# A four-layer graph network on one core: softmaxes over four graphs of two layers, layer 3 on two banks at the end, a pipeline four steps longer

**Profiler page.** The page is one execution under the profiler, slowest core; times in us unless marked ns, Lnnn a source line. Parts: engine busy times, 40 slices in busy tenths (PEclk is TensorE's granted clock), DMA queues, the critical chain, the costliest instruction groups (busy, mean ns, idle before and its releaser), DMA issues. The chain is left out here.

```text
span 554.6 us, 15210 instructions
## 1 busy us (share of the span) xinstructions
PE 536.1 (97%) x4309; PEld 394.0 (71%) x4309; DVE 485.3 (88%) x2348; ACT 435.5 (79%) x1228; POOL 342.9 (62%) x570
## 2 busy tenths in 40 slices
PE   8999999999999999999999999999999999999972
PEld 3556777777777777777777777777777777777651
DVE  5888988998898899889889988898998889888984
ACT  5588887777787888788788888888888888787745
POOL 2677776656565656656565665656565665666645
PEclk9899999999999999999999999999999999999996
DMA  8623020020002121021212102121210000000013
GB/s 326 258 92 95 4 97 1 14 84 2 2 1 78 58 78 35 25 79 59 77 59 71 51 16 78 59 77 59 77 29 36 16 22 20 22 21 21 20 41 132
DMA packets 17416, 33.13 MB, mean 60 GB/s; under 512 B 1715, under 2 KB 10166, under 8 KB 17334
## 3 DMA queue, kind: packets, MB, share of 16 engines
q1 hardware_dynamic: 17046, 31.63, 17.4%
q10 hardware_dynamic: 288, 0.52, 0.3%
HBM read 23.76 MB, written 8.39 MB: 58 GB/s over the span
## 5 line engine op out<-in xcount | busy, mean ns | idle before, releaser
L844 PE MATMUL bank<-w_hi,xt 128*128 128x256 f16 (+3 forms) x1792 | 391.1, 296 | 3.2 <-DVE x L621 1.6
L844 PE MATMUL bank<-w_lo,xt 128*128 128x256 f16 (+3 forms) x896 | 262.1, 296 | 0.0
L844 PEld LDWEIGHTS bank<-w_hi,xt 128*128 128x128 f16 x1792 | 172.6, 99 | 69.6 <-issue 3.7
L422 POOL TENSOR_TENSOR rstd<-veps,minus_half 128x4 f32<-128x4 f32 x78 | 92.6, 1187 | 88.5 <-DVE veps L756 78.3
L437 POOL TENSOR_TENSOR x<-x,s 128x256 f32<-128x256 f32 x64 | 53.3, 833 | 108.8 <-ACT s L481 108.8
L844 PEld LDWEIGHTS bank<-w_lo,xt 128*128 128x128 f16 x896 | 87.7, 98 | 26.9 <-issue 0.3
L607 DVE BATCH_NORM_STATS2 bst<-x 128x6 f32<-128x256 f32 x256 | 101.1, 410 | 1.5 <-POOL x L437 1.1
L621 DVE SCALAR_TENSOR_TENSOR x<-bank,pcol,x 128x256 f32<-128x256 f32 x128 | 60.8, 479 | 1.0 <-PE bank L844 0.9
L469 ACT ACTIVATE s<-bank 128x512 f32<-128x512 f32 x64 | 38.2, 597 | 24.4 <-PE bank L844 20.1
L542 ACT ACTIVATE y<-bank 128x256 f32<-128x256 f32 x64 | 24.6, 384 | 37.9 <-PE bank L844 37.8
L431 POOL TENSOR_TENSOR s<-s,bias 128x256 f32<-128x256 f32 x64 | 46.7, 729 | 0.0
(11 more groups left out here) (123 smaller groups left out, 1160.9 us busy)
## 6 DMA issues: line engine op xcount, KB each, us to landing
x<-in_x SPq DMA_DIRECT2D x16, 512.0 KB, 4.8
out_x<-x SPq DMA_DIRECT2D x32, 256.0 KB, 2.3
xt_f<-in_x_t SPq DMA_DIRECT2D x15, 512.0 KB, 4.4
adj<-in_adj_t SPq DMA_DIRECT2D x16, 256.0 KB, 4.4
x<-in_w ACTq DMA_DIRECT2D x2, 256.0 KB, 4.4
xt_f<-in_x_t SPq DMA_DIRECT2D x2, 256.0 KB, 4.4
adj<-in_w1a SPq DMA_DIRECT2D x1, 512.0 KB, 6.1
adj<-in_wqk SPq DMA_DIRECT2D x1, 512.0 KB, 8.3
```

The costliest lines, as they stand in the source:

```text
L422: gp.tensor_tensor(rstd[:, 1:5, t], veps[:, 1:5, t], minus_half[:], ALU.pow).then_inc(rstd_done, 1)
L844: m = mm(dst, left(a), right(b), start=first and n == 0, stop=last and n == 2, skip_group_check=True)
```

**Timings so far.**

- timed runs, median (lowest to highest): 557.85 us (556.61 to 558.07)
- the profiled execution, its time and its span: 556.51 us, 554.6 us
- PE busy: 536.1 us, 97%
- DVE busy: 485.3 us, 88%
- ACT busy: 435.5 us, 79%
- POOL busy: 342.9 us, 62%
- mean granted clock of PE: 0.989 of full speed

**Reference program.**

```python
def _L2_gnn_ref(X, adj, mask, Wqk, Wv):
    q, k = jnp.split(X @ Wqk, 2, axis=-1)
    v = X @ Wv
    agg = jnp.einsum('bij,bjd->bid', adj, k * mask[:, :, None])
    w = inv_scale * mask * jnp.einsum('bid,bid->bi', q, agg)
    return jax.nn.softmax(w, axis=1)[:, :, None] * v

def _L3_gnn_ref(x, adj_matrix, W_qk, W_v):
    q, k = jnp.split(jnp.einsum('bnd,ed->bne', x, W_qk), 2, axis=-1)
    v = jnp.einsum('bnd,ed->bne', x, W_v)
    scores = jnp.einsum('bnd,bmd->bnm', q, k) * inv_scale
    w = jax.nn.softmax(jnp.sum(scores * adj_matrix, axis=-1, keepdims=True), axis=1)
    return w * v

x = _layernorm(x + _L0_gnn_ref(x, adj, L0_gnn_W), axis=-1)
x = _layernorm(x + _L1_gnn_ref(x, adj, ...), axis=-1)
x = _layernorm(x + _L2_gnn_ref(x, adj, nodemask, L2_gnn_Wqk, L2_gnn_Wv), axis=-1)
x = _layernorm(x + _L3_gnn_ref(x, adj, L3_gnn_W_qk, L3_gnn_W_v), axis=-1)
```

**Change tried.** Steady part: a set of logits covers four graphs of layer 2 and four of layer 3 (columns 0 to 3 and 4 to 7), and softmaxes run in every fourth step (10, 14, ... 66), then every second one (68 to 76): 20 sets in place of 34. The four added steps: V2 and GATE2 come two steps later, layer 3's turn, L3 and DOT3 two, GATE3, STAT3 and OUT four; xt2 and xt3 have seven buffers in place of five. End: from graph 55 on, every other graph uses b_xw0 in place of b_l3 for layer 3; the v of the last six graphs goes to b_mix and b_y1, in turns; the reciprocal roots of the last four norms are taken in two pairs; the last graph is normalised by DVE, not ACT, and stored by a DMA of its own. Besides this, many instructions take another place within their step on all engines (for instance the maximum of a set and k's f16 parts move from the start of step s+1 to the end of step s, and layer 1's turn from the start of a step to the end of the one ahead).

```diff
-V2 = 8
-GATE2 = 9
-TURN3 = 10
-L3 = 10
-DOT3 = 11
-GATE3 = 13
-STAT3 = 14
-OUT = 19
+V2 = 10
+GATE2 = 11
+TURN3 = 12
+L3 = 12
+DOT3 = 13
+GATE3 = 17
+STAT3 = 18
+OUT = 23
...
-NSET = (G + DOT3) // 2 + 1
+SETS = [*range(DOT2 + 3, G + DOT2 - 4, 4), *range(G + DOT2 - 3, G + DOT3, 2)]
+NSET = len(SETS)
...
+LATE = G - 9
+OWN_V3 = G - 6
...
 def set_at(s):
-    return s // 2 if (s - DOT2) % 2 and DOT2 < s < G + DOT3 else None
+    return SETS.index(s) if s in SETS else None

 def set_of(n, g):
-    return (g // 2 * 2 + 1 + (DOT2 if n == 2 else DOT3)) // 2
+    return min(k for k in range(NSET) if SETS[k] >= g + (DOT2 if n == 2 else DOT3))
+
+def share_of(n, g):
+    return (n - 2) * 4 + (SETS[set_of(n, g)] - g - (DOT2 if n == 2 else DOT3))
+
+def l3_waits(g):
+    return g if g < LATE else g - 1
+
+def norms_at(s):
+    k = G + STAT3 - 1 - s
+    return () if k in (1, 3) else (col(s) - 1, col(s)) if k in (0, 2) else (col(s),)
...
+        def l3(g):
+            return b_xw0 if g >= LATE and (g - LATE) % 2 == 0 else b_l3
+        def v3(g):
+            return b_gate[:, D:2 * D] if g < OWN_V3 else (b_mix if g % 2 else b_y1)[:, 0:D]
...
@@ gpsimd
-                    gp.tensor_tensor(rstd[:, 1:5, t], veps[:, 1:5, t], minus_half[:], ALU.pow).then_inc(rstd_done, 1)
+                    if len(norms_at(s - 3)) == 1:
+                        gp.tensor_tensor(rstd[:, 1:5, t], veps[:, 1:5, t], minus_half[:], ALU.pow).then_inc(rstd_done, 1)
+                    else:
+                        gp.tensor_tensor(rstd[:, 3, t - 1:t + 1], veps[:, 3, t - 1:t + 1], minus_half[:, 0:2], ALU.pow)\
+                            .then_inc(rstd_done, 2)
...
@@ scalar
-                    sc.activation(pexp[0:4, k % 2, :], b_ay[0:4, SOFT:SOFT + P], ACT.Exp, bias=nmax[:, k, :],
+                    sc.activation(pexp[0:8, k % 2, :], b_ay[0:8, SOFT:SOFT + P], ACT.Exp, bias=nmax[:, k, :],
                                   accum_out=psums[:, k, :]).then_inc(pexp_done, 1)
...
@@ tensor
                 if (g := at(s, TURN3)) is not None:
                     pe.wait_ge(res_done[2], g + 1)
-                    wait(pe, dot_done[3], g)
+                    wait(pe, dot_done[3], l3_waits(g))
+                    if g == LATE:
+                        pe.wait_ge(s0_done, G)
...
                 if (g := at(s, GATE3)) is not None:
-                    wait(pe, res_done[2], s - GATE2)
-                    wait(pe, res_done[3], g)
-                    times_x(b_gate[:, D:2 * D], lambda h, c: xt3[:, g % XT3, 2 * h + c, :], w3, P, P + D)\
+                    if g < OWN_V3:
+                        wait(pe, res_done[2], s - GATE2)
+                        wait(pe, res_done[3], g)
+                    else:
+                        pe.wait_ge(h1_done, G)
+                        pe.wait_ge(lk_done, G)
+                        pe.wait_ge(res_done[3], g - 1)
+                    times_x(v3(g), lambda h, c: xt3[:, g % XT3, 2 * h + c, :], w3, P, P + D)\
                         .then_inc(v_done[3], 1)
...
-                    mm(b_ay[:, SOFT + P:SOFT + P + 4], pexp[:, k % 2, :], pdiag[:, k % 2, :], start=True, stop=True)\
+                    mm(b_ay[:, SOFT + P:SOFT + P + 8], pexp[:, k % 2, :], pdiag[:, k % 2, :], start=True, stop=True)\
...
-                    turn(b_ay[0:4, SOFT:SOFT + P], logits[:, k, :], ident[:]).then_inc(logits_turned, 1)
+                    turn(b_ay[0:8, SOFT:SOFT + P], logits[:, k, :], ident[:]).then_inc(logits_turned, 1)
...
@@ vector
+                if at(s - 2, OUT) == G - 1:
+                    t = col(G - 1 + STAT[3])
+                    dve.wait_ge(nb3_done, G)
+                    v.tensor_scalar(x[:, G - 1, :], x[:, G - 1, :], rstd[:, ROW[3], t:t + 1], nb[:, 0, t:t + 1],
+                                    ALU.mult, ALU.add).then_inc(last_done, 1)
```

More of the change, by code:

```diff
@@ L72 @@
 SUM_QK2 = 2
-CENTRE_V2 = 3
-LO2 = 5
+CENTRE_V2 = 2
+LO2 = 3
 CENTRE3 = 4
-LO3 = 9
+LO3 = 10
 XTF = 4 * QUAD
 XT1 = 3
-XT2 = 5
-XT3 = 5
+XT2 = 7
+XT3 = 7
 NAT2 = 3
@@ L201, in gnn_stack @@
         junk3 = sb("junk3", [P, ATT])
-        logits = sb("logits", [P, NSET, 4])
-        nmax = sb("nmax", [4, NSET, 1])
+        logits = sb("logits", [P, NSET, 8])
+        nmax = sb("nmax", [8, NSET, 1])
         pexp = sb("pexp", [P, 2, P])
[L207 to L210, removed]
+        psums = sb("psums", [8, NSET, 1])
+        pinv = sb("pinv", [8, NSET, 1])
+        pdiag = sb("pdiag", [P, 2, 8])
+        pcol = sb("pcol", [P, NSET, 8])
         bst = sb("bst", [P, 4, 4, 6])
@@ L379, in _ @@
             for s in range(FIRST, LAST):
-                if (g := at(s, OUT)) is not None and g % 2:
+                if (g := at(s, OUT)) is not None and g % 2 and g < G - 1:
                     sp.wait_ge(out_done, g + 1)
@@ L392, in _ @@
                         load_xt((q + 3) * QUAD, (q + 4) * QUAD, xt_loaded[(q + 3) % 4])
-            sp.wait_ge(stored, 16 * (G // 2))
+            sp.wait_ge(out_done, G - 1)
+            sp.dma_start(out[G - 2], x[:, G - 2, :]).then_inc(stored, 16)
+            sp.wait_ge(last_done, 1)
+            sp.dma_start(out[G - 1], x[:, G - 1, :]).then_inc(stored, 16)
+            sp.wait_ge(stored, 16 * (G // 2 + 1))
         @block.gpsimd
@@ L412, in _ @@
             for s in range(FIRST, LAST):
[L413 to L417, removed]
+                if 0 <= s - 3 < G + STAT3 and norms_at(s - 3):
                     t = col(s - 3)
@@ L437, in _ @@
                     gp.tensor_tensor(x[:, g, :], x[:, g, :], s0[:, g % 2, 0:D], ALU.add).then_inc(res_done[0], 1)
[L438 to L445, removed]
+                if (g := at(s - 1, MIX1)) is not None:
+                    r = g % 2
+                    pool.wait_ge(ex_done, g + 1)
+                    wait(pool, ty_done, g - 1)
+                    gp.tensor_tensor(alpha[:, r, :], adj[:, g, :], ex[:, r, :], ALU.mult).then_inc(alpha_done, 1)
+                if (g := at(s - 2, RES1)) is not None:
+                    pool.wait_ge(hi2_done, g + 1)
+                    gp.tensor_tensor(nat2[:, g % NAT2, 1, :], x[:, g, :], nat2[:, g % NAT2, 0, :], ALU.subtract)\
+                        .then_inc(lo2_done, 1)
+                if (g := at(s - 4, STAT3)) is not None and norms_at(s - 4):
+                    pool.wait_ge(rstd_done, s - 3)
+                    for t in norms_at(s - 4):
+                        gp.tensor_scalar(nb[:, 0, t:t + 1], mv[:, 3, t, 0:1], rstd[:, 3, t:t + 1], -1.0,
+                                         ALU.mult, ALU.mult).then_inc(nb3_done, 1)
                 if s == CENTRE_QK2:
@@ L465, in _ @@
             for s in range(FIRST, LAST):
+                if s == HI1A:
+                    act.wait_ge(w1a_loaded, 16)
+                    sc.activation(w1[0][:, :, 0:2 * D], w1a_f, ACT.Copy, scale=SCALE).then_inc(w1a_hi, 1)
+                if (g := at(s + 1, HEAD)) is not None and g % 2 == 0:
+                    if g == 2:
+                        act.wait_ge(xt_half, 16)
+                    if g % QUAD == 0:
+                        act.wait_ge(xt_loaded[g // QUAD % 4], 16 * (g // QUAD // 4 + 1))
+                    wait(act, xw0_done, g - 2)
+                    sc.activation(xt0[:, g % 4:g % 4 + 2, 0, :],
+                                  xt_f[:, g % XTF:g % XTF + 2, :, :].rearrange("p g c n -> p g (c n)"), ACT.Copy,
+                                  scale=X_SCALE).then_inc(xt0_hi, 1)
+                if s == HEAD:
+                    for c in range(C):
+                        act.wait_ge(w0_loaded[c], 16)
+                        sc.activation(w0[0][:, c, :], w0_f[:, c, :], ACT.Copy, scale=SCALE).then_inc(w0_ready, 1)
+                if (g := at(s, HEAD)) is not None and g % 2 == 0:
+                    if g % QUAD == 0:
+                        act.wait_ge(a_loaded[g // QUAD % 4], 16 * (g // QUAD // 4 + 1))
+                    wait(act, ak_done, g + 2 - NA)
+                    sc.activation(a16[:, g % NA:g % NA + 2, 0, :], adj[:, g:g + 2, :], ACT.Copy, scale=A_SCALE)\
+                        .then_inc(a_hi, 1)
                 if (g := at(s, MIX1)) is not None:
@@ L473, in _ @@
                     sc.activation(ams[:, g % 2, 0, :], adj[:, g, :], ACT.Copy, scale=ms2[:, g:g + 1]).then_inc(ams_hi, 1)
+                if s == HI1B:
+                    act.wait_ge(w1b_loaded, 16)
+                    sc.activation(w1[0][:, :, 2 * D:3 * D], w1b_f, ACT.Copy, scale=SCALE).then_inc(w1b_hi, 1)
+                if (g := at(s - 1, L0)) is not None:
+                    act.wait_ge(h0_done, g + 1)
+                    sc.activation(s0[:, g % 2, 0:D], s0[:, g % 2, 0:D], ACT.Relu).then_inc(relu0_done, 1)
+                if (g := at(s, MIX1)) is not None:
+                    act.wait_ge(spread_done, g + 1)
+                    sc.activation(lk[:, g % 2, :], b_y1[:, D + 2:D + 2 + P], ACT.Prelu, bias=sj[:, g % 2, :],
+                                  alpha=SLOPE).then_inc(lk_done, 1)
+                if (g := at(s, TURN1)) is not None:
```

(152 more changed lines are left out.)

218 lines of the change are left out of this document (55 added, 163 removed).

**Effect.** Faster: a run takes 0.66% less time than it did.

| | before | after |
|---|---|---|
| timed runs, median | 557.28 us | 553.60 us |
| ratio of after to before | | 0.9934, 95% interval 0.9917 to 0.9951 |
| span of the profiled execution | 554.6 us | 551.7 us |
| PE, DVE, ACT, POOL busy | 536.1, 485.3, 435.5, 342.9 us | 533.9, 495.0, 435.8, 342.4 us |
| softmaxes (second turns) | 34 | 20 |

The change gained 0.66%, 3.7 us in the timed medians and 2.9 us in the two profiles. The four timed executions before the change lie 1.4 us apart (556.61, 556.70, 557.85, 558.07), and 18 executions taken with the first four experiments had a median of 556.55 us, 18 with the last two 556.64; against those the gain is 3.0 us, as in the profiles. The longest stretches answer to the earlier trace rows: busy time by stretch, after.

What follows compares the result with a forecast made beforehand. PE bounds the steady part, latency the drain. Gains of 3.5 (softmaxes), 1.5 (drain) and 0.5 us (end) make 5.5, less about 0.5 for a slower fill: 552.8 us predicted, range 549.3 to 558.3.

Steps and rivals of the forecast that it cites:

- the drain: Layer 3's last k products, bound by latency: longer pipeline and second bank together, 3.5 us later against 5 us earlier, 1.5 gained.
- 14 softmaxes fewer: Steady part, on PE: 34 sets become 20, each worth 0.25 us whatever its columns, 3.5 us less.
- work postponed out of the steady part: Some 5 us of PE work (V2, L3, V3 of the last graphs) moves into idle time of the drain.
- slower fill: Start of the kernel: about 0.5 us lost.
- step 63 to the k product of step 68: Stretch before layer 3's last steps: the prediction gave it no term.
- eight steps of layer 3 in place of six: Drain: with a second bank a step takes 3.1 to 3.3 us, about 26 us for 22.5.
- last k product to last norm: End chain of 9.5 us: earlier V3 and one root take perhaps 2 us off, four gates give 1.5 back, 0.5 gained.
- The other side: Layer 1's turn waits for ScalarE's copy, 0.1 us in each of 64 steps: 6.4 us, 560 us; slower given 0.15.

Runs made afterwards that it cites:

- the first four experiments: Changed kernel with sets of two; sets of two and old lags; one bank for layer 3; plain end: medians 558.67, 555.73, 557.85, 560.08 us.
- the last two: Changed kernel with layer 3's v in the shared bank to the end; with the last four norms' roots one by one: medians 555.82, 554.66 us.

**Why the prediction was right in its sum and wrong in its account of the drain.**

**The main cause.** The kernel became 0.66% faster (557.28 to 553.60 us; 2.9 us by the profiles) because TensorE, which is busy without a break through step 63, does 14 softmaxes fewer at 0.24 us each, and because the end was rebuilt so that the longer pipeline, which sets of four graphs need, does not eat that gain. With sets of two graphs put back into the changed kernel it took 558.67 us, where the kernel before took 556.55 us beside it. With the sets of four kept and the end left plain (one bank for layer 3, v in the shared bank, roots one by one) it took 560.08 us, also slower than before. With the rebuilt end and the new order within a step alone, at sets of two and the old lags, it took 555.73 us, 0.15% less than before. By the profiles this alone gains 1.4 us of the 2.9; the four more steps then cost 3.2 us and the sets of four bring 4.7 (in both figures 0.7 us is TensorE's lower clock in the trace between them). The new order within a step was never run by itself.

The terms of the forecast, in us, beside what the traces show. A step moves each graph on by one stage; step 63 is the last in which layer 0 has a graph, the k product is layer 3's product of the adjacency with k, and from the one of step 68 on a chain of waits sets the pace.

| term | forecast | measured |
|---|---|---|
| 14 softmaxes fewer | 3.5 | 3.5 |
| work postponed out of the steady part | 5 | 5.3 |
| slower fill | -0.5 | -0.6 |
| step 63 to the k product of step 68 | nothing | -0.8 |
| eight steps of layer 3 in place of six | -3.5 | -4.2 |
| last k product to last norm | 0.5 | -0.2 |
| sum | 5.0 | 3.0 |

**The softmaxes: right.** The forecast took 0.25 us a set from the distances of starts on TensorE and 14 sets, 3.5 us. Steps of 8.18 us with and 7.94 us without a softmax, in both traces, give 0.24 us, and eight columns cost what four did. Sets of two put back (14 more sets up to there) moved step 63 by 3.5 us.

**The postponed work: right in size.** The forecast had some 5 us of TensorE work leaving the steady part. Two kernels with sets of two that differ in the four steps alone are 5.3 us apart in step 63.

**The fill: right.** It was to be half a microsecond slower. The first product of layer 1 with alpha starts at 28.06 us before and 28.08 after; but a kernel with the new order at sets of two and the old lags falls 0.6 us behind over the fifth to the ninth of these products, and stays 0.6 us behind through step 63.

**The drain: the step that failed.** The forecast let the longer pipeline and the second bank together gain 1.5 us, 5 us earlier against 3.5 us later. The 5 us were real at step 63 but not at the start of the drain: 8.2 us ahead in step 63 became 7.4 us by the k product of step 68. For this stretch the forecast had nothing. The stretch holds a new wait in three steps, which the busy time hides; the timeline of TensorE and its weight loads after the change has

```profile
493.71 0.47 ACT L563 ACTIVATE xm<-bank,ms 128x256 f32<-128x256 f32 x1
...
494.23 0.22 PEld L892 LDWEIGHTS bank<-nat,ams 128*128 128x128 f16 x3 [0.22 <-ACT xm L563]
```

where layer 2's product waits for ScalarE's copy, which now runs behind layer 1's: 0.22 us of idle weight load in each of the three, and none before the change. (Six matmuls of layer 0, 0.22 us each, stood ahead of it and covered it until layer 0 ran out of graphs.) Then eight steps of layer 3 took 26.7 us where six had taken 22.5, 4.2 us more and not 3.5. The last five of them took 2.9 to 3.15 us each, where the forecast had 3.1 to 3.3; the first two, in which layer 2's last graphs are still in work, took 4.0 and 4.25 us, and that is what it missed. Together the gain at the last k product was 3.2 us where the forecast had 4.5, its slower fill taken off. The forecast had folded a large cost and a large gain into one small number. Split by runs: four more steps by themselves, at sets of two, made the kernel 3.2 us slower (0.7 us of it by the clock); with the second bank taken away the changed kernel took 3.3 us more.

**The tail: missed by 0.7 us.** The forecast had half a microsecond gained from the last k product to the last norm (2 us from an earlier v and one root in place of two, less 1.5 for two more gates); it lost 0.2 (9.71 us for 9.50). With the same remedies and only two gates behind the last softmax (sets of two, old lags) this stretch took 7.7 us: the remedies were worth 1.8 us, 0.6 of them since the last v no longer ran at the lower clock, and the two more gates cost 2.0. Taken out of the changed kernel one by one, each remedy weighs more: with v in the shared bank it took 2.6 us more (1.4 us of it since TensorE's clock fell to its lower level there), with single roots 1.4 us (0.7 us of it for the same reason).

**The other side** was to be a new wait of layer 1's turn on ScalarE in each of 64 steps. It did not come: steps without a softmax last 7.94 us in both kernels. (Its 6.4 us on top of 552.8 make 559.2 us, not quite the 560 given.) The wait on ScalarE that did come was that of layer 2's product, in three steps.

**The sum.** Forecast were 5.0 us, the terms as measured make 3.0, and the profiles differ by 2.9. The timed medians differ by 3.7 us and came out at 553.6 for a forecast 552.8. That the number came so near is in part luck: the 5.0 us were taken off 557.85 us, one of the two longer executions of four, and the kernel before has a median of 556.6 us over 18; by 5.0 us less than that it would be 551.6. It was a right number on an account that had the drain and the tail too cheap.

**What to carry to other kernels.**

Where one engine is busy without a break, an operation is worth the distance of starts that it occupies on that engine, and what batching saves can be counted: 0.24 us a set here. But batching over more items lengthens the pipeline, and the price of that stands in the drain, where the bound is a chain: price the extra steps at the chain's length (here 2.9 to 3.15 us each with two banks and 3.5 to 3.7 with one), separately from the work that moves, and look which engine's order sets the chain once a buffer is doubled. Changes of the end, here worth 3.3, 2.6 and 1.4 us, can be what decides the sign of the whole.

**What the runs showed of the hardware.**

**The clock of TensorE falls at the end by chance, and the end is where it costs.** In the drain TensorE has waits in every step (after the change it is busy for 2.8 of the 4 us from 532 to 536 us), and its granted clock went to the lower level at different places in different executions: behind the last matmul after the change (1.00 through 546 us, then 0.50), under the last v in the kernel before, under the last softmax with sets of two in the long pipeline and with single roots, where nine matmuls took 1.64 us and 0.7 us were lost, already under the last step of layer 3 with the plain end (1.5 us lost), and under the serial gates with v in the shared bank, where six took 1.45 us for the 0.83 of the full clock (1.4 us lost). With single roots the clock fell at 538 to 539 us, ahead of every instruction that this edit changes: an edit that does not touch these matmuls can show such a 0.7 us.

**The same happens at the start, and moves whole traces by 1.4 us.** Busy time by stretch, after the change and then with sets of two in the long pipeline:

```profile
12.00:18.00 6.00, 5.75 (x27) 3.53 (x27) 5.19 (x16) 3.13 (x6) 2.88 (x4) 0.72 1.04 395
18.00:22.50 4.50, 3.86 (x22) 2.91 (x23) 3.73 (x14) 2.32 (x7) 3.57 (x7) 1.00 1.03 403
```
```profile
12.00:18.00 6.00, 4.33 (x27) 2.87 (x27) 5.20 (x16) 3.02 (x6) 2.92 (x4) 1.00 1.04 394
18.00:22.50 4.50, 3.90 (x14) 2.37 (x15) 3.47 (x12) 1.78 (x6) 3.63 (x7) 0.62 1.03 402
```

Where the stretch at the lower clock fell into 12 to 18 us, in which TensorE at full clock is busy for only 4.33 of 6 us, 22 matmuls were done between 18 and 22.5 us; where it fell into those 4.5 us, 14 were, and the first product of layer 1 came at 29.5 in place of 28.1 us. All three traces with the late stretch are the three with the shift of 1.4 to 1.6 us, and in one trace (single roots) the clock stays at 1.00 through the first 30 us and the product comes at 27.9 us. The kernels of the other two late traces (one bank, shared v) have the same instructions as the changed kernel up to there, so the edits are not the reason. That the longer of the timed executions of one kernel, such as the two at 558 us against two at 556.7 before the change, have the same reason is likely and not shown, as each kernel has one trace. The Trainium skill, page "TensorE: Matmul & The Clock Gate", section "Part 1: The HAM clock gate (the "warmup" mystery)", says of the first rise of the clock that its place varies from run to run, since the window in which activity is watched runs freely and is not reset when a kernel starts. What varies here is a later fall and rise, and it varies in the same manner: 29.5 and 29.7 us in two executions and 28.1 in another for the same instructions.

**Spacing of matmuls.** At the full clock the starts of f16 matmuls lie 0.215 to 0.22 us apart at 512 columns and 0.11 us at 256, each with a weight load of its own between. The Trainium skill, page "TensorE: Matmul & The Clock Gate", section "Back-to-back issue gap", gives N/2.4 + 2.5 ns (216 ns at 512 columns) as the gap of an isolated matmul, and about 131 ns at 512 columns as what a stream of weight loads and matmuls sustains. This kernel is such a stream, and its 0.215 to 0.22 us follow the first figure and not the second.
